# An early-fusion block with a mixture of experts: dense products in fp32, norms scaled in the turning product, an order per engine, experts' low halves on GpSimd

### What does this kernel compute?

```python
h = patch_sums(x) @ channel_weights            # 14*14 = 196 tokens per sample
h = concatenate([h, txt], axis=1)              # + 128 text tokens: L = 324, D = 192
h = h + block(_layernorm(h))
h = h + experts(_layernorm(h))

def block(x):
    xn = _ln(x, ln1_g, ln1_b)
    q, k, v = heads(xn @ attn_qkv_w + attn_qkv_b)             # 12 heads of 16
    ao = softmax(mask(q @ k.T * scale), window 64) @ v
    ao = ao @ attn_proj_w + attn_proj_b
    q2, k2, v2 = heads(xn @ ssm_qkv_w + ssm_qkv_b); q2, k2 = elu(q2) + 1.0001, elu(k2) + 1.0001
    so = (q2 @ cumsum(k2 * v2)) / (q2 @ cumsum(k2) + 0.0001)
    so = _ln(so @ ssm_out_w + ssm_out_b, ssm_ln_g, ssm_ln_b)
    x2 = x + (ao + so) @ out_w + out_b
    h = gelu(_ln(x2, lnm_g, lnm_b) @ mlp_w1 + mlp_b1)         # width 768
    return x2 + (h @ mlp_w2 + mlp_b2)

def experts(x):                                               # 8 experts, the best 2 of each token
    scores, idx = top_k(x @ Wg + bg, 2)
    return sum over the 2 of scores * (gelu(x @ W1[e] + b1[e]) @ W2[e] + b2[e])
```

### Which lines change?

- The block's dense products take fp32 operands. The block's weights are loaded straight into place; none is split.
- A norm ahead of a product is no longer applied on VectorE: VectorE centres and applies the gain, a diagonal matrix of the inverse deviations is made, and the product that turns a tile multiplies by it; the norm's bias is added when the result leaves PSUM. The first two norms in a row use one set of statistics. Transposes are fp32.
- Residuals are added on TensorE, as a product with the identity that opens the accumulation. The projection of the attention accumulates into the bank of the turned norm.
- Each engine has a written order of its own (steps are sample.name.number), and PSUM tiles have written places.
- All 32 pieces of the experts' weights have their low halves made on GpSimd, the block's rescaled other keys are made on VectorE; the experts' biases are split all at once and go through device memory. Biases to columns are turned by one transpose.
- Each sample has six pixel buffers of its own. The output's rows are stored ahead of the rows to gather.
- In the expert part, the spare copies of an expert's weights hold the first layer only; the second layer's weights are read in place by a register's offset.

```diff
-        def order_of(engine):
-
-            turns = []
-            for n in range(S):
-                at = now = behind = 0.0
-                for i, (name, k) in enumerate(STEPS):
-                    behind = BEHIND.get((name, k), behind)
-                    at = max(at, now + n * behind)
-                    now += LENGTHS[name]
-                    turns.append((at, n, i, (n, name, k)))
-            return [step for _, _, _, step in sorted(turns, key=lambda turn: turn[:3])]
...
+        ORDERS = dict(
+            pe=(
+                "0.tok.0 0.tok.1 0.tok.2 0.T.0 0.qk.0 0.qk.1 0.qk.2 1.tok.0 0.qk.3 0.v.0 1.tok.1 0.v.1 0.v.2 1.tok.2 0.sc.0 1.T.0 "
...
+            act=(
+                "0.tk.0 0.eA.0 0.hi.0 0.hi.1 0.hi.2 0.hi.3 0.va.0 0.va.1 0.va.2 1.tk.0 1.eA.0 0.cut.0 1.hi.0 0.cut.1 1.hi.1 0.cut.2 "
...
+                "1.se.2 0.cut.9 0.cut.10 0.cut.11 1.eA.2 0.eA.3 0.cut.12 0.cut.13 0.cut.14 0.cut.15 0.cut.16 0.hxs.0 1.eA.3 0.cut.17 "
+                "0.eA.4 0.cut.18 0.gel.0 1.hxs.0 0.cut.19 0.gel.1 1.eA.4 0.cut.20 0.cut.21 1.gel.0 0.cut.22 0.cut.23 1.gel.1 0.cut.24 "
+                "0.gel.2 0.cut.25 1.gel.2 0.cut.26 0.gel.3 0.cut.27 0.gel.4 0.cut.28 0.gel.5 0.cut.29 0.cut.30 0.cut.31 1.gel.3 1.gel.4 "
+                "1.gel.5 0.hxf.0 0.zhi.0 0.eA.5 1.hxf.0 1.zhi.0 1.eA.5 "),
+            dve=(
...
+            dve=(
+                "0.red.0 0.red.3 0.pat.0 0.red.1 0.red.4 0.pat.1 0.red.2 0.red.5 0.pat.2 0.ln.0 0.cen.0 0.dia.0 0.ym.0 1.red.0 0.eB.0 "
+                "1.red.3 1.pat.0 0.lo.0 1.red.1 0.lo.1 0.lo.2 1.red.4 1.pat.1 0.lo.3 1.red.2 0.ko.0 0.ko.1 1.red.5 1.pat.2 1.ln.0 "
...
+                "1.eB.1 0.att.2 1.att.1 0.nrs.1 0.nrs.2 1.nrs.0 0.eB.2 1.att.2 0.ln.2 0.cen.2 1.nrs.1 0.dia.2 1.nrs.2 1.eB.2 0.eB.3 "
+                "1.ln.2 1.cen.2 0.ln.3 1.dia.2 0.cen.3 0.dia.3 1.eB.3 0.rh.0 0.eB.4 1.ln.3 1.cen.3 1.dia.3 1.rh.0 1.eB.4 0.ln.4 0.zap.0 "
+                "1.ln.4 0.eB.5 0.zlo.0 1.zap.0 0.rt.0 1.zlo.0 1.eB.5 1.rt.0 "),
+            pool=(
+                "0.rs.0 1.rs.0 0.low.0 0.low.1 0.low.2 0.low.3 0.sl.0 0.sl.1 1.sl.0 1.sl.1 0.sl.2 0.sl.3 1.sl.2 1.sl.3 0.low.4 0.low.5 "
+                "0.low.6 0.low.7 0.rs.2 0.low.8 0.low.9 0.low.10 0.low.11 0.low.12 0.low.13 1.rs.2 0.low.14 0.rs.3 0.low.15 0.low.16 "
+                "0.low.17 0.low.18 1.rs.3 0.low.19 0.low.20 0.low.21 0.low.22 0.low.23 0.low.24 0.low.25 0.low.26 0.low.27 0.low.28 "
+                "0.low.29 0.low.30 0.low.31 0.rs.4 1.rs.4 "))
...
+        def run_steps(engine, stage, after=lambda n, name, k: None):
+            for step in ORDERS[engine].split():
+                n, name, k = step.split(".")
+                n, k = int(n), int(k)
+                stage[name](samples[n], k)
...
-            yield from width(wqkv[:, :, 0], qkv_w, 3 * D)
-            yield from width(wqkv[:, :, 1], sqkv_w, 3 * D)
-            yield from width(wsout, sout_w, D)
-            yield from width(wproj, proj_w, D)
-            yield from width(wm1, mlp_w1, HID)
-            yield from width(wout, out_w, D)
-            yield from width(wg, Wg, NE)
-            yield from halves(wm2, mlp_w2)
...
-            def load_x(s, h):
-                m = s.n * NH + h
-                if m >= NXIN:
-
-                    of = samples[(m - NXIN) // NH]
-                    sp.wait_ge(of.x_read, (m - NXIN) % NH + 1)
-                sp.dma_start(xin[:, m % NXIN, :], x_v[s.n, h // 3, h % 3, :, :]).then_inc(s.x_loaded[m % NXIN], 16)
...
+            def load_x(s):
+                for g in range(3):
+                    for h in (g, 3 + g):
+                        sp.dma_start(s.xin[h][:, :], x_v[s.n, h // 3, h % 3, :, :]).then_inc(s.x_loaded[h], 16)
...
+            def load_weight(name, w, from_):
+                sp.dma_start(w[:, 0], from_[0:DA]).then_inc(weight_loaded[name], 16)
+                sp.dma_start(w[0:DB, 1], from_[DA:D]).then_inc(weight_loaded[name], 16)
...
+        def load_biases(eng, g):
+            e = BIAS_GROUPS[g]
+            eng.dma_start(wexps[DB:DB + 2, e, 3 * HID:4 * HID], bias_rows[:, e, 0:HID]).then_inc(biases_in[g], 16)
+            eng.dma_start(wexps[0:2, e, W1C + W2C:EC], bias_rows[:, e, HID:HID + D]).then_inc(biases_in[g], 16)
...
-            def deviation(s, k):
-                pool.wait_ge(s.var_ready, k + 1)
+            def rs(s, k):
+                pool.wait_ge(s.var_ready, k - (k > 0) + 1)
                 hold(pool)
-                pool.tensor_scalar(s.rstd[:, :], s.mv[:, :, 1], EPS, None, ALU.add).then_inc(s.eps_added, 1)
-                pool.wait_ge(s.eps_added, k + 1)
-                pool.tensor_tensor(s.rstd[:, :], s.rstd[:, :], mhalf[:, :], ALU.pow).then_inc(s.rstd_ready, 1)
...
+                n = 2 if k == 0 else 1
+                pool.tensor_tensor(s.rstd[:, 0:n, :], s.spread[:, 0:n, :], mhalf[:, 0:n, :], ALU.pow).then_inc(s.rstd_ready, 1)
...
+            def low(_, m):
+                pool.wait_ge(split_hi, m + 1)
+                rows, n, dst, _ = all_pieces[m]
+                pool.tensor_tensor(dst[1], stage[m % NSLOT][rows, 0:n], dst[0][rows], ALU.subtract).then_inc(split_lo, 1)
...
-            def transpose_split(s, k):
-                pe.wait_ge(s.x16_ready, k + 1)
-                o = open_tile(s, ("xT", k))[:, :].bitcast(fp16)
-                for t in range(T):
-                    for part in range(3):
-                        ins = nc.tensor.transpose(o[:, part * L + t * P:part * L + (t + 1) * P],
-                                                  s.x16[:, t, part * DA:(part + 1) * DA], ident16[0:P, 0:P])
-                ins.then_inc(s.fullsem(("xT", k)), 1)
-
-            def terms(a, b):
-
-                return ((a(0, 128, 0), b(0, 128, 0)), (a(0, 128, 1), b(0, 128, 0)), (a(0, 128, 0), b(0, 128, 1)),
-                        (a(0, 128, 2), b(0, 128, 2)), (a(0, DB, 2), b(0, DB, 3)))
...
+                for o, rows, c, name in ((a, 128, slice(0, DA), ("TA", k)), (b, DB, slice(DA, D), ("TB", k))):
+                    for t in range(T):
+                        cols_t = o[0:rows, t * P:(t + 1) * P]
+                        if k in (0, 3, 4):
+                            ins = mm(cols_t, from_[:, t, c], s.diag[:, t, :], start=(t == 0 and k != 3), stop=(t == T - 1), skip_group_check=True)
+                        else:
+                            ins = nc.tensor.transpose(cols_t, from_[:, t, c], ident[0:P, 0:P])
+                    ins.then_inc(s.fullsem(name), 1)
...
+                        mm(o_t, ident[0:P, 0:P], residual[:, t, :], start=False, stop=False, skip_group_check=True)
...
+            def hid(s, j):
+                a, b = wait_xT(s, 4)
+                if j == 0:
+                    pe.wait_ge(weight_loaded["wm1"], 32)
+                o = open_tile(s, ("hid", j))[:, 0:L]
+                mm(o, wm1[:, 0, j * 128:(j + 1) * 128], a, start=True, stop=False)
+                mm(o, wm1[0:DB, 1, j * 128:(j + 1) * 128], b, start=False, stop=True).then_inc(s.fullsem(("hid", j)), 1)
...
+            def sec(s, j):
+                wait_read(pe, s, ("hid", j))
+                if j == 0:
+                    pe.wait_ge(weight_loaded["wm2"], 16)
+                for pair, (t0, t1) in enumerate(PAIRS):
+                    for t in range(t0, t1):
+                        ins = mm(s.at(("ye", pair))[0:P, (t - t0) * D:(t - t0 + 1) * D], s.bm[:, j % NM, t * P:(t + 1) * P], wm2[:, j, :],
...
-                    A(s.bm[:, j % NB, :], s.at(name)[:, 0:L], ACT.Gelu, bias=bh[:, j:j + 1])
-                    A(s.bm16[:, j % NM, 0, :], s.at(name)[:, 0:L], ACT.Gelu, bias=bh[:, j:j + 1]).then_inc(s.readsem(name), 1)
...
+            def gel(s, j):
+                wait_full(act, s, ("hid", j))
+                A(s.bm[:, j % NM, :], s.at(("hid", j))[:, 0:L], ACT.Gelu, bias=bh[:, j:j + 1]).then_inc(s.readsem(("hid", j)), 1)
...
-            def affine(s, k, buf):
-                dve.wait_ge(s.rstd_ready, k + 1)
...
+            def dia(s, k):
+                if k == 0:
+                    dve.wait_ge(setup, NSETUP)
+                dve.wait_ge(s.rstd_ready, {0: 1, 2: 2, 3: 3}[k])
                 for t in range(T):
...
+                    ins = V.tensor_scalar(s.diag[:, t, :], ident[0:P, 0:P], s.rstd[:, 0, t:t + 1], None, ALU.mult)
+                ins.then_inc(s.diag_ready, 1)
...
-            def split(s, k, src):
-                if k >= 1:
-                    wait_full(dve, s, ("xT", k - 1))
-                d = s.x16
-                V.tensor_copy(d[:, :, 0:DA], src[:, :, 0:DA])
-                link(V.tensor_copy(d[:, :, 2 * DA:2 * DA + DB], src[:, :, DA:D]))
-                V.tensor_tensor(d[:, :, DA:2 * DA], src[:, :, 0:DA], d[:, :, 0:DA], ALU.subtract)
-                V.tensor_tensor(d[:, :, 2 * DA + DB:2 * D], src[:, :, DA:D], d[:, :, 2 * DA:2 * DA + DB], ALU.subtract)\
-                    .then_inc(s.x16_ready, 1)
...
+            def zap(s, _):
+                dve.wait_ge(s.rstd_ready, 4)
+                for t in range(T):
```

(64 more changed lines are left out.)

1219 lines of the change are left out of this document (513 added, 706 removed), and 18 rows, old and new, of tables (TILES, act, dve, pe).

### What did one profiled run look like?

The page is one execution under the profiler, slowest core; times in us unless marked ns, Lnnn a source line. Parts: engine busy times, 40 slices in busy tenths (PEclk is TensorE's granted clock), DMA queues, the critical chain, the costliest instruction groups (busy, mean ns, idle before and its releaser), DMA issues. The chain is left out here.

```text
span 410.5 us, 7669 instructions; the slowest of 8 cores (400.5 to 410.5 us)
## 1 busy us (share of the span) xinstructions
PE 249.9 (61%) x3052; PEld 189.7 (46%) x3052; DVE 227.3 (55%) x510; ACT 146.7 (36%) x276; POOL 162.8 (40%) x185
## 2 busy tenths in 40 slices
PE   0030595987865977776585599620405988877660
PEld 0020443545744746654353356520305888877550
DVE  2548469237126252543938676567656966786520
ACT  1032153253421401240240547621333756655430
POOL 6610052462308020320403535345153566676533
PEclk9999996799786556655855559955555999999995
DMA  8798012005102200220022132340351233322311
GB/s 180 140 217 179 2 42 56 2 3 147 50 2 63 74 0 4 78 60 0 13 66 57 41 95 71 75 128 0 94 156 39 51 48 55 55 41 37 53 20 19
DMA packets 21603, 25.79 MB, mean 63 GB/s; under 512 B 4268, under 2 KB 16816, under 8 KB 21568
## 3 DMA queue, kind: packets, MB, share of 16 engines
q1 hardware_dynamic: 18112, 21.18, 20.8%
q0 software_dynamic: 3456, 4.13, 6.9%
HBM read 22.37 MB, written 2.93 MB: 62 GB/s over the span
## 5 line engine op out<-in xcount | busy, mean ns | idle before, releaser
L548 POOL TENSOR_TENSOR wexps<-stage,wexps 128x576 f16<-128x576 f32 (+2 forms) x32 | 47.1, 1490 | 51.8 <-ACT wexps L1236 51.8
L844 POOL DMA_INDIRECT out_dram<-yg,row_out x18 | 34.2, 1898 | 29.5 <-DMA out_dram<-yg,row_out 14.0
L869 PE MATMUL banks<-ident,z 108*128 108x108 f16 x108 | 11.3, 287 | 54.5 <-DVE z L1411 54.5
L869 PEld LDWEIGHTS banks<-ident,z 108*128 108x128 f16 x108 | 9.0, 139 | 56.7 <-DVE z L1411 37.5
L1703 DVE TENSOR_TENSOR he<-he,he 128x384 f16<-128x384 f32 x36 | 19.8, 559 | 18.9 <-ACT he L1341 18.8
L835 POOL DMA_INDIRECT xg<-z_rows,row_in x18 | 22.5, 1252 | 16.9 <-DVE row_in L1647 5.5
L1241 ACT ACTIVATE xT<-banks 128x972 f16<-128x972 f16 x10 | 9.8, 980 | 46.3 <-PE banks L869 46.3
L781 POOL TENSOR_SCALAR rstd<-mv 108x3 f32<-108x3 f32 x10 | 2.8, 280 | 58.3 <-DVE mv L1384 58.3
L1288 ACT ACTIVATE prob<-banks 108x1800 f32<-108x1800 f32 x6 | 10.0, 1672 | 41.0 <-PE banks L992 41.0
L1236 ACT ACTIVATE wexps<-stage 128x768 f16<-128x768 f32 (+1 forms) x32 | 23.2, 756 | 2.4 <-DMA stage<-in_L_ffn_W_dram 2.3
L904 PE MATMUL banks<-cwrep,prob 112*108 112x192 f32 (+1 forms) x24 | 8.2, 531 | 23.1 <-DVE prob L1433 23.1
(11 more groups left out here) (243 smaller groups left out, 700.7 us busy)
## 6 DMA issues: line engine op xcount, KB each, us to landing
xin<-in_x_dram SPq DMA_DIRECT2D x12, 392.0 KB, 6.9
stage<-in_L_ffn_W_dram SPq DMA_DIRECT2D x16, 288.0 KB, 3.3
stage<-in_L_ffn_W_dram SPq DMA_DIRECT2D x8, 384.0 KB, 3.5
stage<-in_L_ffn_W_dram SPq DMA_DIRECT2D x16, 192.0 KB, 3.5
z_rows<-z SPq DMA_DIRECT2D x2, 324.0 KB
stage<-in_L_attn_mlp_w_dram SPq DMA_DIRECT2D x2, 288.0 KB, 3.4
out_dram<-hx SPq DMA_DIRECT2D x2, 243.0 KB
stage<-in_L_attn_mlp_w_dram SPq DMA_DIRECT2D x1, 384.0 KB, 4.0
```

Source lines behind the costliest of these rows:

```text
L548: engine.tensor_tensor(dst[1], stage[slot_of[k]][r, 0:n], dst[0][r], ALU.subtract).then_inc(done, 1)
L844: pool.indirect_dma_start(out=out, out_offset=rows_of(row_out, i), in_=yg[i % NYG][:, :], in_offset=None, compute_op=ALU.add).then_inc(add ...
L869: ins = nc.tensor.transpose(o[:, part * L + t * P:part * L + (t + 1) * P], s.x16[:, t, part * DA:(part + 1) * DA], ident16[0:P, 0:P])
```

### How fast was the old version?

| | before |
|---|---|
| median of 3 runs | 411.84 us (410.01 to 416.59) |
| profiled execution, slowest of its 8 cores | span 410.5 us (cores 400.5 to 410.5) |
| TensorE products, share of the span | 249.9 us, 61% |
| TensorE weight loads | 189.7 us, 46% |
| VectorE | 227.3 us, 55% |
| ScalarE | 146.7 us, 36% |
| GpSimd | 162.8 us, 40% |
| mean granted TensorE clock of this core | 0.765 of full |

### What was predicted before the run?

The prediction took the kernel before as bounded by latency, no engine busy over 61% of the span. It summed 411.8 - 12 (start) - 20 (tail) - 10 (middle) = 369.8, stated as 369 us, range 346 to 392.

### What happened to the run time?

New time over old: 0.9138, so faster.

| | before | after |
|---|---|---|
| median, same chip | 413.07 us (410.01 to 416.59, 4 runs) | 373.76 us (370.62 to 376.24, 4 runs) |
| ratio | | 0.9138, 95% interval 0.901 to 0.9266 |
| profiled execution, slowest core | span 410.5 us | span 370.1 us |
| TensorE products | 249.9 us, 61% | 302.7 us, 82% |
| VectorE, ScalarE, GpSimd | 227.3, 146.7, 162.8 us | 177.6, 121.3, 134.9 us |

A forecast was written before the change was run, and what follows sets the result against it.

The forecast's parts named there:

- Start: Ahead of the first products: unsplit block weights and separate pixel buffers let them start some 12 us earlier.
- Tail: Last norms to first gather: interleaved norms, biases off VectorE, earlier z store; 24 us in place of 44.7, minus 20.
- Middle: Norms and MLP: TensorE's work about even, casts, subtractions, second gelus, affine pass leave the chain; minus 10 us, both samples.
- The strongest way to a slower kernel: Expert weights' staging holds back gelus and statistics, TensorE meets fp32 at low clock: plus 50 us, 425 us; slower 0.04.
- Expert part: From 309 us to the last add at 401: paced by serial adds of 3.5 us and more, unchanged.

### Why was the prediction right, and where it was not?

The forecast was 369 us, as 411.8 less 12 at the start, 20 in the tail and 10 in the middle. The kernel took 373.76 us beside 413.07. The time was met by luck in part: the two ends gave 17 us more than forecast and the middle 19 us less, and these errors nearly cancelled. The main cause of the gain is the work taken away ahead of the first q/k product and behind the MLP, which gave 49 us on the slowest core; the middle took 9 back.

**Start, forecast -12, came to -23.** With both samples' pixels in buffers of their own and no halves of block weights to make, the first q/k product of the slowest core moved from 50.3 to 27.6 us. The term was too small: the step ahead of it, VectorE's first norm, moved by 17 us (from 39.8 to 23.0), and in the kernel before 4.0 us of the other sample's pixel products stood between it and the q/k products. The mechanism held: when the first diagonals were put back by 9.5 us, the kernel took 5.6 us longer and the median core 8.0.

**Tail, forecast -20, came to -26.** The stretch from the end of the MLP to the first gather went from 43.7 to 17.2 us. The reasons I gave, the two samples interleaved and the rows stored earlier, were a part of it. With the samples interleaved and the weight pieces cut earlier in the kernel before, the stretch took 12 us less and the kernel 6 (ratio 0.9858); with that order undone in the kernel after, the stretch took 7 us more and the kernel 5. The earlier store was not tried alone. What I had missed was read in the trace of before, and no run has it alone either: VectorE's last normalizing pass took 4.44 and 4.81 us for three operations, each time beside a row of GpSimd subtractions, and it waited 3.87 us for the last biases to be cut. Both are gone: the pass now reads PSUM and takes 1.25 us for three, and the biases are split early.

**Middle, forecast -10, came to +9: this is the step that failed.** It said that TensorE's work stays even and that everything taken off VectorE and ScalarE leaves the chain. TensorE's work did not stay even: up to the end of the MLP it was busy for 172.5 us before and for 220.1 after, on the slowest cores, and from 26 to 106 us it was full (77.2 of the 80 us, 50.5 before). That is the main cause of the longer middle, and two sizes were wrong in it.

The larger is the cost of an fp32 product. I took busy time over the count of the trace, 333 ns for 192 columns, for one product; but the trace has two records for each, 24 for the 12 pixel products of the code, so a product took 667. The 1.12 us that I had by it for two fp32 products of 324 columns, beside 1.21 for the five fp16 ones they replace, is thus 2.24 (and 2.6 by the ratio of 333 to the 124 ns of an fp16 product, in place of by the columns). The traces after show less than that, but more than even. At the higher rate, two outputs of the q/k products took 1.85 us as ten fp16 products in the kernel before and take 3.0 as four fp32 ones; at the lower rate it is 3.2 and 5.6. So the fp32 products cost 1.6 to 1.7 times the fp16 ones there, where I had called them even. The residuals, which I had said cost little, are 9.2 us of TensorE's work. With every group of products counted at the shortest time that any trace shows for it, TensorE's work up to the end of the MLP is some 126 us before and 156 after: by this estimate, a sum of trace rows, 30 of the 48 us are more work at an equal rate. When 52 of the fp32 products, 29 us busy, were left out, the time fell by 36 us. So TensorE was the bound of the block, and not latency, as I had said of the kernel before and carried over without a look.

The smaller is its rate, to which the same estimate gives the other 18 us or so. The mean of 333 ns mixed two rates as well: two pixel products take 0.90 us in some stretches and 1.61 in others; the granted levels are 2.4 and 1.2 GHz. In the changed kernel TensorE ran at the lower of them from about 27 to 103 us on all eight cores, but for some 1 us on three. Compared with the shortest time of the same products, those between 22 and 130 us took some 33 to 38 us too long per core, where they took 10 to 15 us too long in the kernel before. When 20 fp32 products that nobody reads filled the idle time of TensorE ahead of the first turning, four of the eight cores had the higher rate in the v products of both samples, their excess fell to between 9 and 14 us, and their spans were 337 to 342 us; two cores of the same execution, which lost the rate before the first q/k product, kept an excess of 36 us and took 363 and 364. That is some 25 us between cores of one program, by the rate of one engine. On those four cores the middle took 190 to 194 us, under the 215 of the kernel before: at the higher rate the middle got shorter in spite of the dearer products.

Apart from TensorE, GpSimd's subtractions now stand beside the diagonals that every norm waits for. Two sets of three took 5.35 and 4.07 us in place of 0.65. With four of the subtractions held until the diagonals were made, the kernel took 358.35 us, 15 less. The forecast had counted the low halves on GpSimd as work off the path, and did not ask what runs beside them.

The strongest way to a slower kernel, as forecast, named "TensorE meets fp32 at the low clock" as a part of a loss of 50 us in the middle. It met it, and the middle came out 19 us over my estimate; what the staging buffers cost by themselves was not measured.

**Expert part, forecast unchanged, came to 101.5 us before and 101.6 after** on the slowest cores; by the medians over the cores it went from 104 to 98.

### What carries over to other kernels?

Before you divide busy time by a count, check the count against the code: here one fp32 product is two records, and work called even was some 30 us more. Give an engine's work at both of its rates, and ask what the change does to its idle time just before a long dense stretch: filling 4.4 us of idle there with products nobody reads made four of eight cores some 25 us shorter than the two that lost the rate all the same. When work moves to GpSimd, list what VectorE does beside it from SBUF on the critical path, and make the one wait for the other. The time of eight cores is that of the slowest, so look at all cores: with the attention's two window products of a sample done one behind the other the median core took 6 us less and the kernel 6.5 us more.

### What did the runs show of the hardware?

**The recorded clock can be wrong for 80 us.** The windows of the kernel after, core 6, say 1.00 from 26 to 106 us; with the 16-bit products added, core 5 had the same products at the same durations and says 0.52:

```profile
26.00:106.00 80.00, 77.21 (x415) 34.99 (x414) 33.06 (x61) 15.25 (x33) 13.66 (x10) 1.00 0.25 63
```

```profile
26.00:106.00 80.00, 74.99 (x397) 32.86 (x394) 32.45 (x61) 15.66 (x34) 13.47 (x10) 0.52 0.25 66
```

In both, two v products (four records) take 3.16 us, as on all cores of the kernel after, where five show 1.00 in this stretch and three 0.72. Where they take 1.72 us on a core through both samples, the clock reads 0.83 to 0.89. The durations decide. The Trainium skill, "TensorE: Matmul & The Clock Gate", section "Seeing it yourself", warns that the clock events in traces have been observed to be unreliable; the traces agree.

**A nearly full TensorE stayed at its lower rate for 75 us.** From 27.6 to 103 us on core 6 it was busy for all but a few us, mostly with fp32 products and with stretches of some 3 us of 16-bit ones between them, and only behind 6 us of 16-bit products (97.9 to 103.9) did the rate rise and stay:

```profile
97.92 1.75 PE L913 MATMUL banks<-band,identb 108*108 108x450 bf16 x4
99.60 1.39 PE L890 MATMUL banks<-q,k 16*108 16x171 f16 x36
...
103.91 2.48 PE L922 MATMUL banks<-ident_twice,nmax 108*108 108x108 bf16 x24
106.23 0.92 PE L913 MATMUL banks<-band,identb 108*108 108x450 bf16 x4
```

Yet the 20 added fp32 products raised it within 6.4 us, on all cores. Why the block's own fp32 products did not is open: the number type alone is ruled out, and the runs don't say what else it is. When the q/k and first MLP products with 64 rows were left out, the rate was up by 36 us on seven of eight cores.

**VectorE beside GpSimd.** A diagonal (108x108 fp32, SBUF to SBUF) takes 0.27 us as a rule and up to 4.15 beside GpSimd's subtractions, which took 5.71 us for four both beside it and held behind it. The Trainium skill, "SBUF — State Buffer", section "SBUF: two separate sides", says that VectorE and GpSimd share a port pair as an exclusive lock held for a whole instruction. The trace agrees in kind; one instruction waited longer here than one subtraction lasts (5.71 / 4 = 1.43 us).
